# Weighting the experts' outputs in the chunk loop and adding them in memory, in a cross-attention and mixture-of-experts kernel

## The edit

The softmax weight of a token's two experts needs only the difference of the two logits, D21. ScalarE now writes exp(D21) into the fourth metadata column of each row in the first stage. In the chunk loop GpSimd turns it into the weight of this expert, 1/(1+w) or w/(1+w), and VectorE multiplies it in while it scales the attention output. Both experts' rows go to the same row of `exp_d`, which is a third as large, by a scatter that adds. So `exp_d` is filled with zeros beforehand: 8 transfers of 1 MB and a small one from a cleared tile, issued by SyncE after the loads of the fourth pair. The last stage loads one row a token, and has no weighting.

```diff
--- before.py
+++ after.py
@@ -31,7 +31,7 @@
 WPC = KT * E * 3 * D // NG
 RW = 2 * D + 4
 CB_, CN_, CE_, CU_ = 2 * D, 2 * D + 1, 2 * D + 2, 2 * D + 3
-NOUT = 3 * B * T + P
+NOUT = B * T + P
 
 
 def wait(eng, sem, count):
@@ -211,11 +209,11 @@
         QVM = sb("QVM", [P, 2, 2, P])
         TM = sb("TM", [P, 2, HEADS, P])
         OV = sb("OV", [P, 2, D])
-
-        OC = W[:, 0, 0:16 * D].rearrange("p (u k t d) -> p u k t d", u=4, k=2, t=TPB)
-        OM = W[:, 0, 16 * D:18 * D].rearrange("p (t d) -> p t d", t=TPB)
+        WGT = sb("WGT", [P, 2, 1])
+        DEN = sb("DEN", [P, 1])
+
+        OC = W[:, 0, 0:8 * D].rearrange("p (u t d) -> p u t d", u=4, t=TPB)
         SQS = W[:, 0, 18 * D:20 * D].rearrange("p (t d) -> p t d", t=TPB)
-        OS = W[:, 1, 0:4 * D].rearrange("p (u t d) -> p u t d", u=2, t=TPB)
         OT = W[:, 1, 4 * D:8 * D].rearrange("p (u t k n) -> p u t k n", u=2, t=TPB, k=KT)
         FO = W[:, 1, 8 * D:16 * D].rearrange("p (u t d) -> p u t d", u=4, t=TPB)
         SQ = sb("SQ", [P, 2, TPB])
@@ -242,7 +240,7 @@
 
             for name, per in (("rank_ps", 1), ("attn_ps", 2), ("qg_ps", 2), ("s_ps", 2), ("pT_ps", 1), ("xnT", 2), ("yT", 2),
                               ("pT", 1), ("siga", 4), ("sigb", 4), ("idx", 1), ("rowq", 2), ("ri", 1), ("cbcn", 1),
-                              ("ce", 1), ("d21", 1)):
+                              ("ce", 1), ("d21", 1), ("wt", 1)):
                 eng.wait_ge(S[name], per * NG)
             eng.wait_ge(S["base"], 1)
             eng.wait_ge(S["macc"], 2 * NG)
@@ -287,7 +285,14 @@
             load(1, 1)
             sp.dma_start(gcol[:, :], gwc).then_inc(S["d_w2"], 16)
             sp.dma_start(GW[:, :, :], fwoT.rearrange("(k p) n -> p k n", p=P)).then_inc(S["d_w2"], 16)
-            turns(sp, 2, 4, NG, NG, load)
+            load(2, 0)
+            load(3, 1)
+            sp.wait_ge(S["zero"], 4)
+            for r in range(B * T // (8 * P)):
+                sp.dma_start(exp_d[r * 8 * P:(r + 1) * 8 * P, :].rearrange("(p r) d -> p (r d)", p=P),
+                             wtmp[:, :, :, :].rearrange("p i k d -> p (i k d)")).then_inc(S["d_zero"], 16)
+            sp.dma_start(exp_d[B * T:NOUT, :], wtmp[:, 0, 0, :]).then_inc(S["d_zero"], 16)
+            turns(sp, 4, 4, NG, NG, load)
             sp.wait_ge(S["zero"], 3)
             for i in range(E):
                 sp.dma_start(rows_d[PADROW + i * P:PADROW + (i + 1) * P, :], PADR[:, :]).then_inc(S["d_pad"], 16)
@@ -304,10 +309,10 @@
             def row(c, u):
 
                 if isinstance(c, int):
-                    nu, na = c - 1, 2 * c - 2
+                    nu, na = c - 1, 3 * c - 3
                 else:
                     sp.reg_add(used, c, -1)
-                    sp.reg_mul(added, used, 2)
+                    sp.reg_mul(added, used, 3)
                     nu, na = used, added
                 r = sp.value_load(RTI[0:1, bass.ds(c, 1)], min_val=0, max_val=PADROW + (E - 1) * P)
                 wait(sp, S["xT_ps"], nu)
@@ -320,18 +325,18 @@
             sp.wait_ge(S["d_o0"], 16 * ((NCH + 1) // 2))
             sp.wait_ge(S["d_o1"], 16 * (NCH // 2))
 
-            def pair(b, u):
+            def batch(b, u):
                 if isinstance(b, int):
-                    nu = b - 3
+                    nu = 2 * b - 6
                 else:
                     sp.reg_add(used, b, -3)
-                    nu = used
-                wait(sp, S["os"], nu)
-                for k in range(2):
-                    sp.dma_start(OC[:, u, k], exp_d[bass.ds(b * T + k * B * T, T), :]
-                                 .rearrange("(p t) d -> p t d", t=TPB)).then_inc(S[f"d_oc{u}"], 16)
-
-            turns(sp, 0, 4, B, B, pair, 4)
+                    sp.reg_mul(added, used, 2)
+                    nu = added
+                wait(sp, S["sq"], nu)
+                sp.dma_start(OC[:, u], exp_d[bass.ds(b * T, T), :].rearrange("(p t) d -> p t d", t=TPB))\
+                    .then_inc(S[f"d_oc{u}"], 16)
+
+            turns(sp, 0, 4, B, B, batch, 4)
 
 
         @block.gpsimd
@@ -344,14 +349,15 @@
             g.memset(cumT[:, :], GN).then_inc(S["cmem"], 1)
             g.memset(ones[:, :], 1.0).then_inc(S["cmem"], 1)
             g.memset(mhalf[:, :], -0.5).then_inc(S["cmem"], 1)
-            g.wait_ge(S["cmem"], 6)
+            g.memset(minus[:, :], -1.0).then_inc(S["cmem"], 1)
+            g.wait_ge(S["cmem"], 7)
             sel = lambda t, op, cm, st, fill: g.affine_select(
                 out=t, in_=t, compare_op=op, fill=fill, base=0, pattern=[[st, P]], channel_multiplier=cm)\
                 .then_inc(S["csel"], 1)
             sel(ident[:, :], ALU.not_equal, 1, -1, 1.0)
             i_(wrev[:, :, :], [[0, TG], [-1, E]], E, 0)
             i_(eoff[:, :], [[REG, E]], 0, 0)
-            i_(BNT[:, :, 1], [[T, B], [1, TPB]], B * T, TPB)
+            i_(BNT[:, :, 1], [[T, B], [1, TPB]], 0, TPB)
             i_(BNT[:, :, 0], [[1, B], [0, TPB]], 0, 0)
             i_(MACC[:, 0, 0, :], [[REG // P, E]], 0, 0)
             i_(cio[:, :], [[1, NCH]], 0, 0)
@@ -361,12 +367,12 @@
             g.memset(PADR[:, :], 0.0).then_inc(S["zero"], 1)
             g.wait_ge(S["zero"], 1)
             g.memset(PADR[:, CB_:CB_ + 1], -0.5).then_inc(S["zero"], 1)
-            i_(PADR[:, CN_:CN_ + 1], [[0, 1]], 3 * B * T, 1)
-            g.memset(ROW[:, :, :, CU_:CU_ + 1], 0.0).then_inc(S["cmem"], 1)
+            i_(PADR[:, CN_:CN_ + 1], [[0, 1]], B * T, 1)
             g.wait_ge(S["iota"], 7)
             g.wait_ge(S["zero"], 2)
-            g.wait_ge(S["cmem"], 7)
             g.memset(PADR[:, CU_:CU_ + 1], 0.0).then_inc(S["zero"], 1)
+            g.wait_ge(S["m_ps"], 1)
+            g.memset(wtmp[:, :, :, :], 0.0).then_inc(S["zero"], 1)
 
             def pair(i, u):
 
@@ -410,6 +416,7 @@
                     wait(g, S["cbcn"], m + 1)
                     wait(g, S["ce"], m + 1)
                     wait(g, S["idx"], m + 1)
+                    wait(g, S["wt"], m + 1)
                     for x2 in range(2):
                         wait(g, S["y"], 2 * m + 1 + x2)
                         wait(g, S["rowq"], 2 * m + 1 + x2)
@@ -476,11 +483,13 @@
                         .then_inc(S["seg2"], 1)
                     wait(g, S["seg2"], m + 1)
                     hold(g, S["turn"])
-                    g.tensor_scalar(META[:, w, 2:3], META[:, w, 1:2], 0.0, -float(B * T), ALU.is_equal, ALU.mult)\
+                    wait(g, S["wgt"], m - 1)
+                    hold(g, S["turn"])
+                    g.tensor_scalar(META[:, w, 4:5], META[:, w, 1:2], 0.0, X[:, w, CU_:CU_ + 1], ALU.is_equal, ALU.max)\
                         .then_inc(S["seg3"], 1)
-                    wait(g, S["seg3"], 2 * m + 1)
-                    g.tensor_tensor(META[:, w, 1:2], META[:, w, 2:3], X[:, w, CN_:CN_ + 1], ALU.add)\
+                    g.tensor_scalar(META[:, w, 5:6], X[:, w, CU_:CU_ + 1], 1.0, 1.0, ALU.mult, ALU.add)\
                         .then_inc(S["seg3"], 1)
+                    g.tensor_copy(META[:, w, 2:3], X[:, w, CN_:CN_ + 1]).then_inc(S["seg3"], 1)
                 m, w, on = at(3)
                 if on:
                     wait(g, S["ov"], m + 1)
@@ -488,7 +497,7 @@
                     wait(g, S[f"d_o{1 - w}"], 8 * (m + 1 - (1 - w)))
                     hold(g, S["turn"])
                     g.indirect_dma_start(exp_d, bass.IndirectOffsetOnAxis(ap=IDO[:, w, :], axis=0),
-                                         OV[:, w, :], None).then_inc(S[f"d_o{w}"], 16)
+                                         OV[:, w, :], None, compute_op=ALU.add).then_inc(S[f"d_o{w}"], 16)
                 m, w, on = at(0)
                 if on:
                     wait(g, S["segl"], m + 2)
@@ -505,15 +514,21 @@
                     wait(g, S["ok_ps"], m - 1)
                     g.tensor_tensor(QTM[:, w], XT[:, w, 2:4, :],
                                     RM[:, w].unsqueeze(1).broadcast_to([P, 2, P]), ALU.mult).then_inc(S["qtm"], 1)
-                m, w, on = at(2)
-                if on:
-                    wait(g, S["seg3"], 2 * m + 2)
+                    wait(g, S["seg3"], 3 * m + 3)
+                    g.tensor_tensor(DEN[:, :], META[:, w, 5:6], minus[:, :], ALU.pow).then_inc(S["den"], 1)
+                    wait(g, S["den"], m + 1)
+                    wait(g, S["ov"], m - 1)
+                    g.tensor_tensor(WGT[:, w, :], META[:, w, 4:5], DEN[:, :], ALU.mult).then_inc(S["wgt"], 1)
+                m, w, on = at(2)
+                if on:
+                    wait(g, S["seg3"], 3 * m + 3)
                     wait(g, S[f"d_o{w}"], 8 * (m - w))
                     hold(g, S["turn"])
-                    g.tensor_copy(IDO[:, w, :], META[:, w, 1:2])\
+                    g.tensor_copy(IDO[:, w, :], META[:, w, 2:3])\
                         .then_inc(S["ido"], 1)
 
             phase_a_over(g)
+            g.wait_ge(S["d_zero"], 16 * (B * T // (8 * P) + 1))
             g.wait_ge(S["tables"], 1)
             g.wait_ge(S["segl"], 1)
```

(51 more changed lines are left out.)

## What the kernel has to compute

```python
x = x + xattn(ctx, ctx, layernorm(x), Wk, Wv, bv, Wq, bq, Wo, bo)
h = layernorm(x)                                   # x = x + ffn(h):
x = rms_norm(h, norm_w)
scores = softmax(einsum('bsd,ed->bse', x, Wg))
rw, sel = top_k(scores, 2)
rw = rw / sum(rw, axis=-1, keepdims=True)
# tokens sorted by (sequence, expert); k, v, f by the expert's weights, q by shared ones
o = gsa_chunk(q, k, v, 1 - exp(g), g)              # gated slot attention over each expert's tokens
restored = o brought back to (b, s, TOPK, HEADS, HEAD_V)
out = (restored * rw[..., None, None]).sum(2).reshape(b, s, HIDDEN)
return einsum('bsd,od->bso', rms_norm(out, gnorm_w), Wo)
```

## Where the time went without the edit

| | before |
|---|---|
| time, median of 3 runs | 1762.31 us (1759.89 to 1767.55) |
| profiled execution: its time / its span | 1757.14 / 1755.0 us |
| mean granted TensorE clock | 0.956 |
| TensorE busy | 1621.4 us (92%) |
| VectorE busy | 1234.3 us (70%) |
| ScalarE busy | 1035.2 us (59%) |
| GpSimd busy | 863.5 us (49%) |
| bytes moved by DMA | 144.31 MB |

### Its profile

How to read it: one execution, slowest core, us unless ns; L and a number is a source line. 1 busy time by engine, 2 the same in 40 slices (tenths; PEclk the granted TensorE clock), 3 DMA queues, 4 the chain that set the end, 5 groups by cost and what they waited for, 6 DMA issues and landing times.

```text
span 1755.0 us, 45886 instructions
## 1 busy us (share of the span) xinstructions
PE 1621.4 (92%) x11915; PEld 1334.6 (76%) x11916; DVE 1234.3 (70%) x3456; ACT 1035.2 (59%) x2542; POOL 863.5 (49%) x2029
## 2 busy tenths in 40 slices
PE   7788987259999999999999999999999999999698
PEld 6677765138888888888888888888888888888576
DVE  4566666337777777777777777777777777777587
ACT  2565655136666666666666666666666666666354
POOL 2476767515444444454454454454454444544333
PEclk9898988579999999999999999999999999999899
DMA  8454553221111111111111111111111111111187
GB/s 299 137 200 171 192 198 135 114 73 47 36 45 45 36 45 43 38 45 41 40 45 38 44 45 36 45 45 36 45 45 36 45 45 36 45 36 45 55 286 255
DMA packets 66754, 144.31 MB, mean 82 GB/s; under 512 B 9920, under 2 KB 13632, under 8 KB 65952
## 3 DMA queue, kind: packets, MB, share of 16 engines
q1 hardware_dynamic: 44576, 77.71, 15.2%
q0 software_dynamic: 16720, 51.53, 7.7%
q10 hardware_dynamic: 5424, 14.68, 2.2%
HBM read 79.75 MB, written 64.13 MB: 82 GB/s over the span
## 4 chain that ended last, share of the span: by engine, by line
PE 82%; POOL 5%; issue 5%; DVE 4%; DMA 2%; ACT 1%; SPq 1%; DVEq 0%; ACTq 0%; POOLq 0%
PE ps L809 14%; PE ps L538 13%; PE ps L760 8%; PE ps L779 6%; PE ps L800 6%; PE ps L744 5%; PE ps L797 5%; PE ps L735 4%; PE ps L776 4%; PE ps L786 4%; POOL rows_d L420 4%; PE ps L752 3%; PE ps L788 3%; PE ps L588 2%; PE ps L836 2%
## 5 line engine op out<-in xcount | busy, mean ns | idle before, releaser
L809 PE MATMUL ps<-W,XT 128*128 x540 | 263.3, 610 | 1.0 <-ACT XT L974 0.9
L466 POOL TENSOR_TENSOR FAC<-EF 128x2 f32<-128x2 f32 x135 | 26.8, 198 | 407.9 <-ACT EF L982 407.9
L490 POOL DMA_INDIRECT exp_d<-OV,IDO x135 | 147.5, 1093 | 103.7 <-issue 90.0
L968 ACT ACTIVATE SG<-LS 128x256 f32<-128x256 f32 x135 | 56.3, 417 | 200.8 <-DVE LS L1398 200.8
L1381 DVE SCALAR_TENSOR_TENSOR ST<-SP_,CONT,ps 64x256 f32<-64x256 f32 x270 | 129.4, 479 | 52.6 <-PE ps L735 48.2
L420 POOL DMA_INDIRECT rows_d<-ROW,IDX x128 | 125.3, 979 | 73.6 <-issue 73.6
L760 PE MATMUL ps<-W,XT 128*128 x540 | 153.3, 407 | 0.0
L800 PE MATMUL ps<-KV,TM 128*128 128x64 f32 x1080 | 151.2, 263 | 0.0
L779 PE MATMUL ps<-SIN,AM 128*128 128x64 f32 x1080 | 150.4, 262 | 0.0
L996 ACT ACTIVATE SP_<-ST,FAC 128x256 f32<-128x256 f32 x270 | 122.4, 500 | 37.1 <-PE ps L800 36.8
L809 PEld LDWEIGHTS ps<-W,XT 128*128 128x128 f32 x540 | 92.9, 192 | 66.5 <-issue 66.5
(11 more groups left out here) (227 smaller groups left out, 4556.6 us busy)
## 6 DMA issues: line engine op xcount, KB each, us to landing
X<-rows_d SPq DMA_DIRECT2D x135, 258.0 KB, 2.6
W<-exp_d SPq DMA_DIRECT2D x64, 256.0 KB, 4.1
XS<-in_x SPq DMA_DIRECT2D x16, 512.0 KB, 4.8
X<-in_x SPq DMA_DIRECT2D x32, 256.0 KB, 4.6
out<-W ACTq DMA_DIRECT2D x32, 256.0 KB, 4.6
W<-in_wfkvT ACTq DMA_DIRECT2D x3, 2048.0 KB, 9.0
rows_d<-PADR SPq DMA_DIRECT2D x16, 258.0 KB, 2.5
CTX<-in_ctxT SPq DMA_DIRECT2D x16, 154.0 KB, 2.6
```

What stands on the lines that cost most here:

```text
L490: g.indirect_dma_start(exp_d, bass.IndirectOffsetOnAxis(ap=IDO[:, w, :], axis=0), OV[:, w, :], None).then_inc(S[f"d_o{w}"], 16)
L809: last = mm(ps[:, 6, :], XT[:, w, k, :], W[:, k, bass.ds(e * (3 * D), 2 * D)], start=(k == 0), stop=(k == KT - 1))
```

## Expected

Limits differ by stage: GpSimd's eight scatters mostly set the first stage's pair period, TensorE fills the loop, TensorE (18.50 of 20 us) and DMA (0.96) are busy last. 8 us less, 0, 11 more: 1765 us, range 1750 to 1790.

## Timing with the edit

Change in run time: +2.1%.

| | before | after |
|---|---|---|
| time, median | 1763.38 us (4 runs) | 1799.7 us (1798.73 to 1803.51, 4 runs) |
| profiled execution: its time / its span | 1757.14 / 1755.0 us | 1799.75 / 1798.0 us |
| mean granted TensorE clock | 0.956 | 0.943 |

The ratio is 1.0209 (95% interval 1.0182 to 1.0236): 36 us slower by the medians, 43 us by the two profiled spans.

The account below looks back on a forecast made before the run.

Parts of the forecast that it names:

- 11 us more in the first: First stage: some 0.6 us for each of 16 pairs, 10 us, plus perhaps 1 us for zero fill and memset.
- 0.6 us for each of 16 pairs: First stage: charge for ScalarE's exponential waiting for D21 ahead of the normalization, 10 us in all.
- The strongest case on the slower side: First stage: 3.46 us enters all 16 pairs whole, 55 us against 8 gained, about 1809 us; slower had chance 0.37.
- Last stage: Half the loads and two VectorE passes per batch removed: steady part 4 us, at most 6, plus start; 8 us less.
- Chunk loop: GpSimd's added operations, about 1 us per chunk, fit in its 3.0 us wait for EF; sum 0.
- Zero fill: First stage: filling 8.5 MB with zeros and its memset add perhaps 1 us.

## Looking back

### Why the prediction was wrong

The forecast was 1765 us with no clear change, from 8 us less in the last stage, none in the chunk loop and 11 us more in the first; the time was 1799.7 us against 1763.38, 2.1% slower. The cause is the first stage. The exponential that makes the weight column waits for D21 (the difference of a token's two best logits, which GpSimd computes late in each pair), and in ScalarE's order it stands ahead of the normalization. That alone, put into the kernel before, took it from 1762.82 to 1815.54 us; moved behind the normalization in the kernel after, it took that one from 1799.7 to 1748.3 us.

**The wait was seen, and priced at a sixth of its size.** The prediction had read that the normalization began at 203.57 us and D21 was ready at 207.03, and that the first must now follow the second. It then charged 0.6 us for each of 16 pairs, because GpSimd's scatters "mostly set the pair's period". That is the step that failed. The eight scatters take 9.95 us of a pair's 17 to 22. GpSimd then waits for the indices of the next eight, and these hang on the normalization of the pair behind, though no value goes from one to the other. The link is TensorE's program order: its rank matmuls, which count each token's place in its expert's list, stand behind the transposes of those normalized rows.

So the operations form a ring. In the kernel before it ran: scatters, MB (the normalization's bias, from GpSimd) or the landing of the scatters, normalization, transposes, ranks, indices, scatters. The change put D21 and the exponential in it, ahead of the normalization. Read from one pair of the kernel after: eight scatters 9.95 us (200.51 to 210.46), to the end of D21 at 216.65 another 6.19, to the normalization at 217.16 another 0.51, to the next scatter at 222.92 another 5.76. The sum is 22.41 us, which is the distance of the two first scatters. In the kernel before, the normalization started 2.39 us after the scatters' end (201.18 to 203.57), and 5.07 us later the next scatters began, 17.4 us a turn.

Over the stage, the first scatters of the first and of the last pair lie 324.1 us apart (66.39 to 390.51) against 271.0 before (62.20 to 333.24), 21.6 us a turn against 18.1. That is 53.1 of the 56.9 us; the first pair's scatters also begin 4.2 us later (in every kernel tried they begin 3.5 to 6.5 us later than in this one trace of the kernel before; why stays open). In the 14 turns that have a normalization between two pairs' scatters, it starts 3.4 us later on average, and from its start to the next scatters 0.4 us more pass. In that part TensorE was slower: the four transposes of the pairs shown took 1.12 us against 0.66, and from 120 to 180 us the granted clock was 0.78 against 0.89. A clock that fell by itself is not the cause, since the kernel with the exponential moved back has 0.957 over its whole span, and the one before 0.956.

**The ring is shown by cutting it.** With the rank matmuls put ahead of the transposes, and the exponential and its wait left in place, the kernel took 1751.83 us. With D21 computed about 2.0 us earlier in each pair it took 1770.85 us, 28.9 less. The Trainium skill, page "TensorE: Matmul & The Clock Gate", section "Step-by-step: what each phase is for", states that matmuls stay in program order. The trace agrees: the first rank matmul is at 219.22 us, 4.69 us after its last input was ready at 214.53, and right behind the transposes.

**The strongest case on the slower side came true.** The prediction named it, with the wait on ScalarE and 3.46 us in every pair, 55 us on the first stage; 56.9 came. It was given too little weight, since what would carry the delay to the scatters was not followed through TensorE's order. That the size fits so well is partly luck: 3.46 us was read from one turn, and over the 14 turns D21 was ready 2.95 us behind the normalization's start on average (2.16 to 3.71). The exponential's own 0.4 us a turn, the slower TensorE and the later first pair made up the rest. The total of 1809 us was 9 too high: the last stage gained 13.9 us and not 8, the first lost 1.9 more, and the trace of the kernel before, from which the 56.9 is taken, is of an execution 6.2 us faster than the median.

**Last stage: right in direction, too small.** The forecast let the steady part gain at most 6 us, because it took TensorE's 18.50 busy us in 20 as work that must stay, and closed only the idle 1.5. A busy share was no floor here: fed without waits, the four transposes added 0.44 us to the chain of waits and not 0.66, as they now begin while the products before them still run, and a batch took 2.17 us where it had taken 2.56. Over 28 batches that is 11 us. The granted clock was 1.00 in both. The DMA engines, at 0.96 before and 0.71 now, were not what was waited for: from 1670 to 1745 us of the kernel before no engine waited for a load, while TensorE waited for the rows that VectorE weighted. At the start, from the last scatter's issue to the first transposes, 6.64 us stand against 9.99, although the adding scatter lands 1.4 us later (3.92 against 2.47).

**Chunk loop: right.** The loop took 1260.6 us in both kernels. GpSimd had 3.0 us of waiting for EF (a factor that ScalarE computes) in a chunk, and that took the new operations and a slower scatter. It was more than the 1 us forecast: the wait shrank to about 1.7 us (202.7 us in 122 chunks), so 1.3 to 1.4 us were used up.

**Zero fill: no cost seen.** The forecast gave the fill of 8.5 MB and its memset 1 us. With both in place and the exponential moved behind the normalization, the first stage ended at 402.8 us against 398.4, and by the medians that kernel gained 14.5 us, which the last stage alone accounts for (82.2 us against 96.0). With the exponential added alone, without any fill, the first stage ended at 458.1 us, later than the 455.3 with the whole change. So at most 4.4 us are left for the fill and what the exponential still costs; they were not told apart.

### What to carry to other kernels

An operation that waits can cost more than its duration: list what stands behind it on its own engine, then what stands behind those on the next engine, and go on until the path leaves or comes back to the engine it started from. If it comes back, idle time on the engines of that ring does not hide the wait: here, of 2.0 us by which D21 came earlier, 1.86 were gained in every turn. A new small operation is best put as late in its engine's order as its reader allows: with the exponential behind the normalization the change gained 14.5 us in place of losing 36.

### What the runs showed of the hardware

The adding scatter of 128 rows of 1 KB occupies GpSimd for 1.70 us where the plain one took 1.09, and lands in 3.9 us where it took 2.7. GpSimd's DMA queue from 1000 to 1600 us, 64 such scatters in each trace, before and then after (packets, MB, share of the 16 engines):

```profile
q0 software_dynamic: 3060, 8.38, 3.7%
```

```profile
q0 software_dynamic: 9072, 8.26, 12.4%
```

For about the same bytes there are three times the packets and over three times the engine time. The Trainium skill, page "DMA: Bandwidth & Descriptors", section "Rules for kernel authors", says that an accumulating DMA reads its destination and writes it later, and that one must wait for the earlier DMA's semaphore. The later landing agrees with a read ahead of the write, and this kernel keeps the wait for the scatter before; it costs nothing here, as 3.9 us fit in the 9.4 of a chunk.

GpSimd operations close behind the adding scatter were longer too, from 1000 to 1600 us (busy us, mean ns of one, idle before). QTM and META before:

```profile
L506 POOL TENSOR_TENSOR QTM<-XT,RM 128x256 f32<-128x256 f32 x64 | 46.0, 719 | 0.0
...
L497 POOL TENSOR_SCALAR META<-META,SEGL 128x1 f32<-128x1 f32 x64 | 19.1, 298 | 21.3 <-DVE SEGL L1369 21.1
```

and after:

```profile
L515 POOL TENSOR_TENSOR QTM<-XT,RM 128x256 f32<-128x256 f32 x63 | 58.1, 923 | 0.0
L518 POOL TENSOR_TENSOR DEN<-META,minus 128x1 f32<-128x1 f32 x63 | 48.5, 770 | 0.0
...
L506 POOL TENSOR_SCALAR META<-META,SEGL 128x1 f32<-128x1 f32 x64 | 33.2, 519 | 0.0
```

QTM went from 719 to 923 ns and META from 298 to 519 with the same shapes; why was not tried. QVM, of QTM's size but further from the scatter, stayed near its 719 ns (731). The power of a single column (DEN) takes 0.77 us, not much less than the 1.01 us of four columns in the kernel before.
